# Two VectorE steps moved in a sparse feed-forward: a gate product ahead of a mask step, and a comparison taken in two

**Profile.** How to read it: one execution, slowest core, us unless ns; L and a number is a source line. 1 busy time by engine, 2 the same in 40 slices (tenths; PEclk the granted TensorE clock), 3 DMA queues, 4 the chain that set the end, 5 groups by cost and what they waited for, 6 DMA issues and landing times.

```text
span 404.2 us, 5426 instructions; the slowest of 8 cores (402.9 to 404.2 us)
## 1 busy us (share of the span) xinstructions
PE 387.5 (96%) x2118; PEld 290.1 (72%) x2118; DVE 228.0 (56%) x335; ACT 169.3 (42%) x228; POOL 183.0 (45%) x143
## 2 busy tenths in 40 slices
PE   7899999999999989899999998999999999999996
PEld 6688788888888868574434432789878888888884
DVE  4711955935634987757565716651194683653493
ACT  1744173272164144254356576344527327114211
POOL 3558069175065363517284243224907827404032
PEclk9999999999999999989999999999999999999999
DMA  8846117246034000110114130000621613100002
GB/s 220 256 158 204 54 52 202 59 122 191 2 104 157 0 0 2 42 38 0 54 66 119 54 102 5 0 0 17 218 79 55 204 54 137 72 2 0 2 0 104
DMA packets 10553, 32.41 MB, mean 80 GB/s; under 512 B 1432, under 2 KB 1816, under 8 KB 10528
## 3 DMA queue, kind: packets, MB, share of 16 engines
q1 hardware_dynamic: 10528, 32.07, 25.4%
HBM read 29.43 MB, written 1.05 MB: 75 GB/s over the span
## 4 chain that ended last, share of the span: by engine, by line
PE 74%; DVE 16%; ACT 5%; DMA 2%; issue 2%; POOL 1%; SPq 1%; DVEq 0%; POOLq 0%
PE banks L988 37%; PE banks L996 14%; PE banks L1050 5%; PE banks L1112 4%; PE banks L1192 3%; PE banks L1175 3%; DMA stage<-weights 2%; PE banks L1064 2%; PE banks L1059 2%; DVE first L797 2%; DVE top L798 1%; DVE neg_max L898 1%; DVE mag L800 1%; DVE keep L819 1%; DVE h L826 1%
## 5 line engine op out<-in xcount | busy, mean ns | idle before, releaser
L576 POOL TENSOR_TENSOR w<-stage,w 128x1024 fp32r<-128x1024 f32 x26 | 64.8, 2518 | 47.6 <-ACT w L650 47.6
L988 PE MATMUL banks<-xt_hi,w 128*128 128x512 f32 (+1 forms) x304 | 83.6, 358 | 2.5 <-POOL w L576 1.5
L988 PE MATMUL banks<-xt_hi,wb 128*128 128x512 f32 x256 | 80.0, 390 | 0.9 <-DVE h L839 0.9
L839 DVE TENSOR_TENSOR h<-h,banks 128x512 f32<-128x512 f32 x32 | 21.9, 686 | 97.5 <-ACT h L683 97.5
L683 ACT ACTIVATE h<-banks 128x512 f32<-128x512 f32 x32 | 19.1, 597 | 118.1 <-PE banks L988 118.1
L988 PEld LDWEIGHTS banks<-xt_hi,w 128*128 128x128 f32 x304 | 54.3, 189 | 12.1 <-DVE xt_lo L781 3.4
L988 PEld LDWEIGHTS banks<-xt_hi,wb 128*128 128x128 f32 x256 | 48.1, 188 | 11.7 <-DVE h L839 1.7
L988 PE MATMUL banks<-xt_lo,w 128*128 128x512 f32 (+1 forms) x152 | 54.0, 355 | 0.0
L898 DVE TENSOR_REDUCE neg_max<-banks 128x2 f32<-128x1024 f32 x32 | 38.8, 1219 | 22.3 <-PE banks L1050 22.3
L988 PE MATMUL banks<-xt_lo,wb 128*128 128x512 f32 x128 | 49.8, 389 | 0.0
L576 POOL TENSOR_TENSOR odd<-stage,odd 128x1024 fp32r<-128x1024 f32 x8 | 21.4, 2700 | 58.9 <-ACT odd L650 58.9
(11 more groups left out here) (122 smaller groups left out, 535.4 us busy)
## 6 DMA issues: line engine op xcount, KB each, us to landing
stage<-weights SPq DMA_DIRECT2D x53, 512.0 KB, 4.2
wb<-wb SPq DMA_DIRECT2D x24, 64.0 KB, 2.0
residual<-tokens SPq DMA_DIRECT2D x4, 256.0 KB, 3.5
out<-residual SPq DMA_DIRECT2D x3, 256.0 KB, 2.1
cos<-cosines SPq DMA_DIRECT2D x1, 256.0 KB, 9.1
sin<-sines SPq DMA_DIRECT2D x1, 256.0 KB, 9.9
out<-residual SPq DMA_DIRECT2D x2, 128.0 KB, 1.8
ident<-identity SPq DMA_DIRECT2D x1, 64.0 KB, 4.9
```

The source lines that it names most:

```text
L576: pool.tensor_tensor(piece_home(n, 1), stage[:, n % SLOTS, :], piece_home(n, 0).bitcast(FP32), ALU.subtract).then_inc(w_lo_by_pool, 1)
L839: dve.tensor_tensor(h[u % 2][:, r, :], h[u % 2][:, r, :], gu[:, r % 2, 1, :], ALU.mult).then_inc(h_done, 1)
L988: last = nc.tensor.matmul(gu[:, r % 2, kind, at], w[a][:, k, r, :], xt[b][:, k, at], start=k == 0 and n == 0, stop=k == KC - 1 and n == 2)
```

**Starting point.**

| | before |
|---|---|
| time, median of 3 runs | 406.3 us (406.2 to 406.32) |
| profiled execution: its own time | 405.99 us |
| profiled execution: span of the slowest core | 404.2 us |
| TensorE matmul busy | 387.5 us (96%) |
| VectorE busy | 228.0 us (56%) |
| ScalarE busy | 169.3 us (42%) |
| GpSimd busy | 183.0 us (45%) |
| chain that ended last, TensorE's share | 74% |
| chain that ended last, VectorE's share | 16% |

**Task.**

```python
def _sparsify_2to4(h):
    g = h.reshape(B, S, I // 4, 4)
    _, idx = jax.lax.top_k(jnp.abs(g), 2)
    mask = (pos == idx[..., 0:1]) | (pos == idx[..., 1:2])
    return (g * mask).reshape(B, S, I)
def _L0_ffn_ref(x, w_gate, w_up, w_down):          # H = 512, I = 2048
    h = silu(x @ w_gate) * (x @ w_up)
    return _sparsify_2to4(h) @ w_down
x = x + 0.5 * _L0_ffn_ref(_layernorm(x), ...)
x = x + _L0_attn_ref(_layernorm(x), ...)
x = x + 0.5 * _L0_ffn_ref(_layernorm(x), ...)
```

**Patch.**

`gated(f, 1, 0)`, which ran behind `choose` of block 0, now runs inside it, ahead of its last mask step. In the last block the comparison of rows 0 and 1 leaves `compare`; it is made by `compare_first_pair`, for both halves of the tokens at once, between the third row's `gated` and the fourth's, with a semaphore of its own. `compare` of the last block is left with rows 2 and 3.

```diff
+            def compare_first_pair(f):
+                dve.wait_ge(mag_done, 2 * (f * (BLOCKS + 1) + LAST) + parts(LAST))
+                dve.tensor_tensor(first[:, 0, :], mag[:, 0, :], mag[:, 1, :], ALU.is_ge).then_inc(first_pair_step, 1)
+                dve.tensor_tensor(top[:, 0, :], mag[:, 0, :], mag[:, 1, :], ALU.max).then_inc(first_pair_step, 1)
+                dve.wait_ge(first_pair_step, 3 * f + 2)
+                dve.tensor_tensor(mag[:, 0, :], mag[:, 0, :], mag[:, 1, :], ALU.min).then_inc(first_pair_step, 1)
...
                 at = part_columns(u, part)
-                even, odd = mag[:, 0:R:2, at], mag[:, 1:R:2, at]
+                pairs = slice(1, 2) if u == LAST else slice(0, 2)
+                even, odd = mag[:, 2 * pairs.start:R:2, at], mag[:, 2 * pairs.start + 1:R:2, at]
...
-                dve.tensor_tensor(first[:, :, at], even, odd, ALU.is_ge).then_inc(mask_step, 1)
-                dve.tensor_tensor(top[:, :, at], even, odd, ALU.max).then_inc(mask_step, 1)
+                dve.tensor_tensor(first[:, pairs, at], even, odd, ALU.is_ge).then_inc(mask_step, 1)
+                dve.tensor_tensor(top[:, pairs, at], even, odd, ALU.max).then_inc(mask_step, 1)
                 dve.wait_ge(mask_step, before + 2)
                 dve.tensor_tensor(even, even, odd, ALU.min).then_inc(mask_step, 1)
+                if u == LAST:
+                    dve.wait_ge(first_pair_step, 3 * f + 3)
...
                 dve.tensor_tensor(keep[:, 1:R:2, at], split[:, :, at], keep[:, 0:R:2, at], ALU.subtract).then_inc(mask_step, 1)
+                if (u, part) == (0, 0):
+                    gated(f, 1, 0)
                 dve.wait_ge(mask_step, before + 9)
...
                         if r == 1 and u > 0:
                             masked_low(f, u - 1, 0)
+                        if (u, r) == (LAST, 2):
+                            compare_first_pair(f)
                     compare(f, u, 0)
                     choose(f, u, 0)
-                    if u == 0:
-                        gated(f, 1, 0)
                     apply(f, u, 0)
```

More of the change, by code:

```diff
@@ L185, in macaron_layer @@
         mask_step = sem("mask_step")
+        first_pair_step = sem("first_pair_step")
         masked = sem("masked")
```

**Predicted.** The prediction took TensorE to bound the kernel; 0.9 us from the gate product and 2.1 us from the comparison, 3.0 us of 406.3 us, gave 403.4 us, taken as 403.5 us, between 402.7 and 405.0 us.

**Effect.** The edit cost 1.5% of the run time.

The change made the kernel slower: 412.42 us (411.05 to 413.41) against 406.3 us, a ratio of 1.015 (95% interval 1.0133 to 1.0168), where 403.5 us was forecast. The profiled execution took 411.05 us, the least of the six, with a span of 409.2 us on its slowest core; before it was 405.99 us with 404.2 us.

The account below looks back on a forecast made before the run.

Parts of the forecast that it names:

- TensorE bounds the kernel: Feed-forward stages: TensorE is busy for 96% of the span, so each part wins only a TensorE stop and slow running behind.
- The early gate product: Second block's first gate product, about 1.2 us sooner, removes TensorE's 0.44 us stop per feed-forward stage: 0.9 us.
- only change places: Second block's masking: mask product only exchanged with the gate product, so work behind both starts when it did before.
- The early comparison: Last block: three new operations fit VectorE's 4.75 us idle time; TensorE's mask wait and uneven products go, winning 2.1 us.
- the 1.5 us counted on: Last block: the last half's mask should be ready more than 1.5 us sooner, its first two operations having half the work.
- the way to a slower kernel: Early comparison late on VectorE delays the last gate product about 1 us per stage: about 407.3 us; slower, chance 0.03.
- The two gains: Both feed-forward stages: 0.9 us from the moved gate product plus 2.1 us from the comparison, 3.0 us of 406.3 us.

**Why the prediction was wrong.**

The main cause: moving the gate product ahead of the last mask step let TensorE run on sooner. That pulled GpSimd's split of the next weights (it makes their low half, behind a silu that TensorE's products release) into VectorE's masking of the second block, which stretched from 2.50 to 6.87 us and held up the third block's first gate product. TensorE stopped for 2.7 us in each feed-forward, 5.4 us in all, and on the slowest core its granted clock fell to 0.50 behind both stops. With the change complete and only that split made to wait for the masking, the kernel took 403.37 us beside 406.58 us for the kernel before; without the wait the change took 412.42 us.

- **TensorE bounds the kernel, and the change can win only what TensorE waits.** Right as far as it went. That the chain of waits lies on TensorE nearly everywhere in these stages was a generous reading: in the first feed-forward of the kernel before, the chain left TensorE for 11 us ahead of the second block's gate product and for 17 us ahead of the last half's down products. Missing was the other direction: the change could also create a stop where there was none.
- **The early gate product removes TensorE's 0.44 us stop in each stage.** Right. Measured from the silu of the first block's last row, the third block's first silu came 38.08 us later instead of 38.86 us, so TensorE was 0.78 us ahead. That is the stop and the slow running behind it (48 products in 11.22 us, against 10.88 us at an even pace).
- **The gate product and the mask step only change places, "so the work behind both starts when it did before".** This is the step that failed. It holds for VectorE: its masking of the second block starts 38.65 us after that silu in both kernels. The comparison ahead of it did start 0.81 us sooner (26.55 instead of 27.36 us), but its first operation then took 2.90 us instead of 2.10 us beside GpSimd, whose four splits there had not moved (they started 21.24 us after that silu in both kernels), and the lead was gone. It doesn't hold for the next split: ScalarE and GpSimd make it behind the silu of the third block's first row, which TensorE's products release, so it moved forward by the 0.78 us (on GpSimd from 40.48 to 39.70 us). In the kernel before, the last masking product and that split started within 0.04 us of each other on every core and in both stages, and the product went first each time. TensorE's lead of 0.78 us upset that order, and so did 1.23 us of delay put on VectorE in the kernel before, which alone brought it to 418.2 us.
- **VectorE's slack before the third block's gate product.** The prediction didn't look at it. It was 2.55 us (the product done at 80.39 us, TensorE ready for it at 82.94 us), TensorE's lead took 0.78 us of it, and the blocking added 4.37 us. That leaves 2.6 us of stop; 2.7 us were measured.
- **The early comparison fits into VectorE's 4.75 us of idle time and wins 2.1 us.** Right in the second feed-forward, where TensorE's down products run through without a wait. The last half's masking started 1.35 and 1.45 us sooner behind the last gate product in the two stages, a little less than the 1.5 us counted on. In the first stage its second operation took 2.88 us beside a weight split and pushed the last gate product back by about 1 us; the wait shrank only from 0.66 to 0.26 us, and the 24 products behind it still took 5.98 us. The prediction had named this as the way to a slower kernel, but it cost only part of a gain: with this comparison alone the kernel took 405.5 us against 406.58 us.
- **The two gains add up to 3.0 us, so 403.4 us.** 406.3 less 3.0 is 403.3 us, a slip of 0.1 us. The two parts do win about that when the collision is taken away: 406.58 less 403.37 is 3.2 us. That it fits so well is luck in part, as two terms were off in opposite ways. The gate product gave 0.78 us in each stage, 1.6 us instead of 0.9 us, as the slow running behind its stop went too. The comparison gave 0.4 us in the first stage and 1.2 us in the second, 1.6 us instead of 2.1 us. The mechanism that was left out outweighed both.

How the loss adds up in the second feed-forward, on the slowest cores: from its first long run of products (270.83 us before, 273.15 us after) to the end of the span (404.2 and 409.2 us) it takes 133.4 us before and 136.05 us after, 2.7 us more. The stop gives 2.7 us in place of 0.44 us, the 48 products behind it 12.83 us in place of 11.18 us, together 3.9 us. The last half's wait of 0.66 us and its 0.56 us of uneven running (6.00 us for 24 products, against half of 10.88 us) went, 1.2 us back. That leaves 2.7 us. From the silu of the first block's last row to that run of products it took 232.2 us before and 234.9 us after, 2.75 us more, and that silu came 0.43 us sooner in the run after. Together that is the 5.0 us between the two spans. The median after lies 6.1 us above the one before; what it has beyond the profiled execution was not taken apart.

The Trainium skill, page "SBUF — State Buffer", section "Who interferes with whom", says that a VectorE instruction with two inputs in SBUF contends with a GpSimd instruction that reads SBUF, and that one with at most one SBUF input outside the two-port performance modes doesn't. The traces agree with both: the masking product, with both inputs in SBUF, took 2.85 us beside a split instead of 0.68 us. The gate product, whose second input is in PSUM, took 0.68 us at 79.71 us in the kernel before while a split ran.

**What to carry to other kernels.**

When a change lets the bounding engine run ahead, list what its progress triggers on other engines, and see what that work will now overlap; an engine that is off the path is not therefore harmless. An order between two engines that holds by hundredths of a microsecond and by no wait is worth writing down as a wait, above all where the two block each other: here one such wait on GpSimd made the difference between 412.42 and 403.37 us. Ask of each collision whether anything on the path waits behind it: with the split held back it fell on VectorE's next group, the low halves of the masked block, and stretched it from 2.60 to 5.78 us at no cost.

**What the runs showed of the hardware.**

Beside back-to-back splits, VectorE and GpSimd took turns by whole instructions. In the kernel after, the third masking product was issued at 78.07 us, behind a split that ran from 77.91 to 80.41 us, and took 2.89 us instead of 0.68 us. The fourth was issued at 80.89 us, behind a split that had begun at 80.37 us, ended some 0.6 us behind that split, and took 2.85 us. GpSimd lost little by it: its two splits took 5.27 us, against 4.75 us where they were held back until the masking was done. So here each short VectorE instruction waited for a whole GpSimd one.

The clock behind nearly equal stops (2.66 to 2.84 us) was not equal. Over eight cores and two stages it fell in eight of sixteen cases. Where it fell, the 48 products behind the stop took 12.53 to 12.83 us, and where it stayed, 11.17 to 11.20 us. Cores 0 and 5 kept it both times and ended at 405.2 and 407.2 us, cores 2 and 6 lost it both times and ended at 408.3 and 409.2 us. Core 3 lost it at one of these stops and once more in the attention (granted 0.96 between 170 and 260 us), and ended at 409.2 us too. The time is that of the slowest core, so a stop that costs the clock only in some cases can cost it every time: in each of the six executions after, the core with the lowest mean clock had 0.987 or less, where it was 0.992 in the profiled execution before.
